# Second expert layer: every expert over every token, or tokens sorted by expert into 128-token tiles

**Profile.** One profiled execution on the slowest core, in us unless ns is written; L12 is line 12 of the kernel. 1 busy time (PEld: TensorE's weight loads), 2 busy tenths in 40 slices (PEclk: granted clock), 3 DMA queues, 4 the chain that ended last, 5 costly groups with the idle time before them and its releaser, 6 DMA issues.

```text
span 504.9 us, 8333 instructions
## 1 busy us (share of the span) xinstructions
PE 455.8 (90%) x2867; PEld 304.3 (60%) x2867; DVE 302.7 (60%) x847; ACT 269.0 (53%) x484; POOL 124.7 (25%) x154
## 2 busy tenths in 40 slices
PE   6978999889799999999999888899999987989970
PEld 6977889765344334437896773434534424879960
DVE  4645867467878888642443668888887742212223
ACT  4643555665457666865636225466565672125630
POOL 8472005005382111100100300111110032503461
PEclk9879999999989999979999989999999989799995
DMA  8777535017302000000002300420000007140004
GB/s 300 317 242 215 158 110 173 22 32 292 105 13 59 16 10 1 0 2 1 1 0 64 109 1 16 145 60 17 16 17 1 0 21 282 73 109 11 14 19 126
DMA packets 28320, 40.03 MB, mean 79 GB/s; under 512 B 3877, under 2 KB 19872, under 8 KB 27768
## 3 DMA queue, kind: packets, MB, share of 16 engines
q1 hardware_dynamic: 26088, 35.54, 21.4%
q0 software_dynamic: 2192, 3.97, 2.5%
HBM read 27.40 MB, written 13.39 MB: 81 GB/s over the span
## 4 chain that ended last, share of the span: by engine, by line
PE 66%; DVE 15%; ACT 6%; DMA 4%; issue 4%; POOL 2%; DVEq 1%; SPq 0%; POOLq 0%; ACTq 0%
PE PS L532 12%; PE PS L566 11%; DVE mx L1391 7%; PE PS L806 6%; PE PS L551 4%; PE PS L705 4%; PE PS L427 4%; PE PS L846 4%; PE PS L837 3%; ACT wc_late L984 3%; DMA wa<-wa_dram 2%; PE PS L696 2%; PE PS L713 2%; PE PS L680 1%; PE PS L682 1%
## 5 line engine op out<-in xcount | busy, mean ns | idle before, releaser
L1391 DVE TENSOR_REDUCE mx<-PS 128x1 f32<-128x512 f32 x256 | 161.6, 684 | 37.2 <-PE PS L532 36.7
L984 ACT ACTIVATE wc_late<-PS 128x1024 f32<-128x1024 f32 x128 | 123.9, 1023 | 58.4 <-PE PS L551 58.3
L532 PE MATMUL PS<-Kp,Qs 128*128 128x512 f32 x256 | 96.8, 454 | 7.9 <-DVE mx L1391 5.7
L532 PEld LDWEIGHTS PS<-Kp,Qs 128*128 128x128 f32 x256 | 42.4, 189 | 74.0 <-issue 36.4
L566 PE MATMUL PS<-wc_late,v_c 128*16 128x512 f32 x512 | 70.5, 624 | 1.2 <-ACT wc_late L984 1.2
L1756 POOL CAST Kp<-Ks 32x512 fp32r<-32x512 f32 x48 | 29.1, 607 | 134.0 <-PE PS L551 87.8
L551 PE MATMUL PS<-Qm,Kp 32*128 32x512 f32 x256 | 35.7, 505 | 2.5 <-ACT wc_late L984 1.4
L1099 ACT ACTIVATE work<-PS,late 128x160 f32<-128x160 f32 x64 | 19.9, 397 | 33.0 <-PE PS L837 33.0
L1298 DVE SCALAR_TENSOR_TENSOR x_tok<-PS,cw,x_tok 128x128 f32<-128x128 f32 x64 | 18.0, 344 | 29.5 <-PE PS L806 29.5
L1074 ACT ACTIVATE work<-PS,late 128x512 f32<-128x512 f32 x32 | 20.3, 684 | 24.9 <-PE PS L682 24.9
L806 PEld LDWEIGHTS PS<-wb,work 128*128 128x128 f32 x256 | 32.5, 200 | 1.5 <-issue 0.5
(11 more groups left out here) (284 smaller groups left out, 704.1 us busy)
## 6 DMA issues: line engine op xcount, KB each, us to landing
wa<-wa_dram SPq DMA_DIRECT2D x8, 514.0 KB, 10.2
wa<-wc_dram SPq DMA_DIRECT2D x2, 2048.0 KB, 11.9
wc_late<-wc_dram SPq DMA_DIRECT2D x2, 2048.0 KB, 10.6
wb<-wb_dram SPq DMA_DIRECT2D x8, 256.0 KB
y_pairs<-work SPq DMA_DIRECT2D x28, 64.0 KB, 1.7
late<-late_dram SPq DMA_DIRECT2D x1, 1508.0 KB, 8.6
Ks<-k_parts SPq DMA_DIRECT2D x28, 48.0 KB
Qs<-q_parts SPq DMA_DIRECT2D x28, 48.0 KB
```

Of the source, the lines that this page charges most:

```text
L532: filled(mm(p, Qs[:, G % 3, qt * P:(qt + 1) * P], Kp[:, G % 3, j, :], start=True, stop=True), (L, "max", G, qt, j))
L984: A(E4[:, 2 * (i % 2) + jp, :, :], p, ACT.Exp, scale=float(HD[L]) ** -0.5).then_inc(taken[f"s{jp}"], 1)
L1391: V.reduce_max(mx[:, G % 2, qt, j:j + 1], p, AX.X).then_inc(taken[filled_at[key][0]], 1)
```

**Old kernel.**

| what | before |
|---|---|
| time, median of 3 | 504.1 us |
| the profiled execution's own time | 507.23 us |
| its span | 504.9 us |
| TensorE busy | 455.8 us (90%) |
| VectorE busy | 302.7 us (60%) |
| ScalarE busy | 269.0 us (53%) |
| GpSimd busy | 124.7 us (25%) |
| DMA moved | 40.03 MB |
| chain that ended last | PE 66%, DVE 15%, ACT 6%, DMA 4%, issue 4% |

**Reference program.**

```python
# second expert layer, D = 128, E = 8, TOPK = 2
mla_out = ao @ o_w + o_b
probs = jax.nn.softmax(mla_out @ router_w + router_b, axis=-1)
topw, topi = jax.lax.top_k(probs, TOPK)
topw = topw / (topw.sum(-1, keepdims=True) + 1e-08)
combine = jnp.sum(jax.nn.one_hot(topi, E, dtype=probs.dtype) * topw[..., None], axis=-2)
h1 = jnp.einsum('bsd,edf->ebsf', mla_out, w1) + b1[:, None, None, :]
h1 = jax.nn.gelu(h1, approximate=False)
h2 = jnp.einsum('ebsf,efd->ebsd', h1, w2) + b2[:, None, None, :]
moe_out = jnp.einsum('bse,ebsd->bsd', combine, h2)
return hs + 0.3 * moe_out
```

**Change tried.** The second expert layer is now sorted as the first one is. For each batch the routing is counted (`count_a` 2 and 3), places are computed, the rows of the attention's output are transposed to tokens (`mrow`) and scattered by GpSimd (`rows_out`). Each batch has 15 tiles of 128 rows, padding included (2 x 4 + 8 - 1); a tile takes fp32 products with its expert's weights from a ring of six, its 128 result rows are stored, and GpSimd gathers them (`results_back`); VectorE adds two weighted rows per token (`sum_b`). Batch 1's rows are scattered ahead of batch 0's gathers on GpSimd. Between the batches' tiles lie two loops without an item and 20 products whose result is not used (`keep_warm`). Batch 0's routing runs inside the first attention loop, batch 1's sums inside the second. Splitting the weights and activations into halves is gone. The ring and buffers lie where the first layer's weights were, so the last layer's weights for experts 0 to 7 are loaded once the sums are done, and those for 12 to 15 before the second loop's end. In the second attention three head groups of batch 0 and one of batch 1 have their queries and keys stacked on chip (before: one of batch 0).

```diff
 CD = 32
 FI = 0.3 * 0.7
-ON_CHIP = ((0, 0), (0, 1), (0, 2), (0, 4), (1, 0))
-SELECT = ((0, 0), (0, 1), (0, 2), (1, 0))
+ON_CHIP = tuple((L, G) for L in range(2) for G in (0, 1, 2, 4))
+NSEL = 3
+WB = 4 * MB // 2 + 2
+NTB = 2 * TPB + EB - 1
+NTG = NTA + (NTB, NTB)
+RINGB = 6
+GAP_B = 2
...
@@ -310,29 +322,45 @@
             G, kt = divmod(i, TPB)
             if place == 0:
-                return ({1: [("stackQ", 2)], 4: [("sum_a", 1, 0)], 8: [("stackQ", 4)]}.get(i, []) if L == 0 else []) + {2: [("turn", G - 1)] * (G > 0),
+                return ({1: [("stackQ", 2)], 4: [("sum_a", 1, 0)], 8: [("stackQ", 4)]},
+                        {4: [("sum_b", 1, 0)], 9: [("stackQ", 4)]})[L].get(i, []) + {2: [("turn", G - 1)] * (G > 0),
...
             out = ({4: [("sum_a", 1, 1)], 5: [("cT", 1)], 6: [("qk", 1, 0)], 7: [("stackK", 4)], 9: [("v", 1)]},
-                   {0: [("cT", 1)], 1: [("qk", 1, 0)], 2: [("qk", 1, 1)], 4: [("vsum", 0)], 9: [("tanh", 1)],
-                    10: [("coh", 1)], 13: [("v", 1)], 14: [("vsum", 1)]})[L].get(i, [])
...
+                   {1: [("vsum", 0)], 4: [("sum_b", 1, 1)], 5: [("cT", 1)], 6: [("qk", 1, 0)], 7: [("qk", 1, 1)],
+                    8: [("stackK", 4)], 10: [("tanh", 1)], 11: [("coh", 1)], 13: [("v", 1)], 14: [("vsum", 1)]})[L].get(i, [])
+            mid = NG * TPB
+            out += ({mid + 3: [("aoT", 0)], mid + 4: [("proj", 0)], mid + 5: [("mrow", 0), ("logits", 0)],
+                     mid + 7: [("count_a", 2)], mid + 9: [("gates_b", 0)], mid + 12: [("weightsT", 0), ("ring", 0), ("ring", 1)],
+                     mid + 13: [("bias", 0), ("ring", 2), ("ring", 3)], mid + 14: [("ring", 4), ("ring", 5)]},
+                    {mid + 5: [("aoT", 0)], mid + 6: [("proj", 0)], mid + 9: [("y", 0)],
+                     STEPS - 6: [("logits", 0)], STEPS - 4: [("count", 0)]})[L].get(i, [])
             return out
...
+        LATE_B = {(1, 0): [("turn", NGB - 1)], (2, 1): [("aoT", B - 1)], (4, 0): [("proj", B - 1)],
+                  (5, 0): [("mrow", B - 1), ("logits", B - 1)], (8, 0): [("count_a", 3)], (11, 0): [("gates_b", B - 1)],
+                  (12, 0): [("weightsT", B - 1)], (13, 0): [("bias", B - 1)]}
+        XP_B = {(2, 1): [("xp", 2, 1)], (6, 1): [("xp", 2, 2)], (10, 1): [("xp", 2, 3)], (16, 2): [("xp", 3, 0)],
+                (18, 1): [("xp", 3, 1)], (22, 1): [("xp", 3, 2)], (26, 1): [("xp", 3, 3)]}
+        NEXT_B = {(24, 0): [("sum_b", 0, None)], (24, 2): [("cT", 0)], (25, 2): [("qk", 0, 0)], (26, 0): [("qk", 0, 1)],
+                  (27, 0): [("stackK", 0), ("stackK2", 0)], (27, 2): [("stackQ", 0), ("stackK", 1)],
+                  (28, 0): [("stackQ", 1), ("v", 0)], (28, 2): [("max", 0, 0), ("max", 0, 1)],
+                  (29, 0): [("stackK", 2)], (29, 2): [("max", 1, 0), ("max", 1, 1)],
+                  (30, 0): [("stackQ", 2)], (30, 2): [("max", 2, 0), ("max", 2, 1)],
+                  (32, 0): [("max", 3, 0), ("max", 3, 1), ("tanh", 0)], (32, 2): [("place", 0), ("max", TPB, 0), ("coh", 0)],
+                  (33, 2): [("maxT", 0), ("max", TPB, 1)]}
+        def fill_jobs(n, place):
+            at = (n, place)
+            return [(0, k) for k in LATE_B.get(at, [])] + [(0, k) for k in XP_B.get(at, [])] + [(1, k) for k in NEXT_B.get(at, [])]
+        def item_b(n):
+            return n if 0 <= n < NTB else n - GAP_B if NTB + GAP_B <= n < 2 * NTB + GAP_B else None
...
+                def mrow(b):
+                    wait_taken(pe, ("mla", b))
+                    transposes(("mrow", b), spot("m0"), [mlaT[:, (b * TPB + t) * P:(b * TPB + t + 1) * P] for t in range(TPB)])
...
-            pe.wait_ge(wb_split, EB)
-            def b_h1(n):
-                b, e = divmod(n, EB)
-                pe.wait_ge(mla_split, b + 1)
-                p = claim(("b1", n), f"s{n % 2}")
-                m = slice(b * S, (b + 1) * S)
+            def b_h1(m):
+                g, i = 2 + m // NTB, m % NTB
+                pe.wait_ge(ring_set, sum(NTA) + m + 1)
+                wait_taken(pe, ("xp", g, i // 4))
+                p, w = claim(("b1", m), ("p2", "p3")[m % 2]), wb_ring[:, m % RINGB, :]
                 for c in range(2):
-                    last = split(p[:, c, :], [(wb_high[e], wb_low[e], slice(c * P, (c + 1) * P),
-                                               mla_high[:, m], mla_low[:, m])])
-                filled(last, ("b1", n))
-            def b_out(n):
-                e = n % EB
-                wait_taken(pe, ("b1", n))
-                hb = h1 if n % 2 == 0 else h2
-                p = claim(("b2", n), "m1" if n % 2 else "m0")
-                for t in range(TPB):
-                    for k in range(2):
-                        o = MB + k * P
-                        last = mm(p[:, t * P:(t + 1) * P], hb[:, k, t * P:(t + 1) * P], wb[:, e, o:o + P],
-                                  start=(k == 0), stop=(k == 1))
-                filled(last, ("b2", n))
+                    last = mm(p[:, c * P:(c + 1) * P], w[:, c * P:(c + 1) * P], xTb[:, xp_at(g, i), :], start=True, stop=True)
+                filled(last, ("b1", m))
+            def b_out(m):
+                wait_taken(pe, ("b1", m))
+                p, w = claim(("b2", m), ("p4", "p5")[m % 2]), wb_ring[:, m % RINGB, :]
+                for k in range(2):
+                    o = MB + k * P
+                    last = mm(p[:, 0:P], h1_a[:, m % 3, k, :], w[:, o:o + P], start=(k == 0), stop=(k == 1))
+                filled(last, ("b2", m))
             second = attention(1)
-            b_h1(0)
+            def fill_job(L, name, *at):
+                if name == "max":
+                    at = (*at, ("m1", "pv"))
+                (first, second)[L]["job"](name, *at)
             first["values"](STEPS - 1)
-            b_h1(1)
-            for n in range(NAB):
-                b_out(n)
-                for k in late_jobs.get(n, []):
-                    first["job"](*k)
-                first_of(1, n, 0, n + 1)
-                if n + 2 < NAB:
-                    b_h1(n + 2)
-                first_of(1, n, 1, n)
+            xp(2, 0)
+            for n in range(LOOPS_B):
+                for L, k in fill_jobs(n, 0):
+                    fill_job(L, *k)
+                if item_b(n - 2) is not None:
+                    b_out(item_b(n - 2))
+                for L, k in fill_jobs(n, 1):
+                    fill_job(L, *k)
+                if n == NTB + 1:
+                    keep_warm(20)
+                if item_b(n) is not None:
+                    b_h1(item_b(n))
+                for L, k in fill_jobs(n, 2):
...
+                wait_taken(pe, ("b2", m))
             second["main"]()
             second["job"]("logits", 1)
             second["job"]("count", 1)
...
+            def expert_b(m):
+                b, i = divmod(m, NTB)
+                return dve.value_load(expert_of[0:1, b, i:i + 1], min_val=0, max_val=EB - 1)
+            def ring_b(m, e):
+                if m >= RINGB:
+                    wait_full(dve, ("b2", m - RINGB))
+                V.tensor_copy(wb_ring[:, m % RINGB, :], wb[:, bass.ds(e, 1), :].rearrange("p a n -> p (a n)")
+                              ).then_inc(ring_set, 1)
...
+            def gates_b(b):
+                T = slice(b * TPB, (b + 1) * TPB)
+                dve.wait_ge(expd, 1 + b + 1)
+                link(V.reduce_sum(rsm[:, T], pr[:, T, 0:EB], AX.X))
+                link(V.reciprocal(rsm[:, T], rsm[:, T]))
+                link(V.tensor_tensor(pr[:, T, 0:2], pr[:, T, 0:2], wide(rsm[:, T], 2), ALU.mult))
+                link(V.tensor_tensor(rsm[:, T], pr[:, T, 0], pr[:, T, 1], ALU.add))
+                link(V.tensor_scalar(rsm[:, T], rsm[:, T], 1e-8, 1.0 / 0.3, ALU.add, ALU.mult))
+                link(V.reciprocal(rsm[:, T], rsm[:, T]))
+                for k in range(2):
+                    last = V.tensor_tensor(ga[:, k, T], pr[:, T, k], rsm[:, T], ALU.mult)
+                link(last)
+                V.tensor_tensor(cw[:, T, :], oh[:, 0, T, 0:EB], wide(ga[:, 0, T], EB), ALU.mult)
+                link(V.tensor_tensor(lg[:, T, 0:EB], oh[:, 1, T, 0:EB], wide(ga[:, 1, T], EB), ALU.mult))
+                V.tensor_tensor(cw[:, T, :], cw[:, T, :], lg[:, T, 0:EB], ALU.add).then_inc(cw_ready, 1)
+            def sum_b(b, part):
+                dve.wait_ge(y_got[2 + b], 16 * 2 * TPB)
+                tiles = range(TPB) if part is None else range(2 * part, 2 * part + 2)
+                for k in range(2):
+                    for t in tiles:
+                        T = b * TPB + t
+                        last = V.scalar_tensor_tensor(x1[:, T, :], back_b[b][:, t, k, :], ga[:, k, T:T + 1], x1[:, T, :],
+                                                      ALU.mult, ALU.add)
+                    if k == 0:
+                        link(last)
+                if part == 0:
+                    link(last)
+                else:
+                    last.then_inc(c1_ready, 1)
             def gates_a():
                 dve.wait_ge(expd, 1)
...
```

(140 more changed lines are left out.)

175 lines of the change are left out of this document (61 added, 114 removed).

**Forecast.** TensorE's work was taken to set the pace of the second expert layer's stage. 504.1 us, less 10 in the stage, plus 4 in the attention loops, less 1 for weights: about 497; predicted 497.5, 8 in 10 between 489 and 506.

**Effect.** Slower: a run takes 5.7% more time than it did.

The changed kernel takes 531.91 us (median of 10), the kernel before 502.34 us in the same runs: a ratio of 1.057, 95% interval 1.0537 to 1.0602. It is 29 us slower, where 6.6 us less was forecast.

The account below looks back on a forecast made before the run.

Parts of the forecast that it names:

- TensorE has work nearly all the time, so its work sets the pace.: Second expert layer's stage, 228.94 to 305.85 us: 77 us whose length TensorE's work was said to set.
- The forecast of the work itself: Second expert layer's stage: on TensorE's work alone it falls from 77 to about 65 us.
- Batch 0's tiles and the jobs between them last 22 us, and a gap of 9 us follows.: Second expert layer: batch 1's routing chain takes 31 us against 22; of the 9 us gap 5 were already counted, 4 more.
- Batch 0's gathers follow the scatters by 10 us and land just when they are asked for.: Second expert layer: gathers come 10 us after the scatters and land near tile 7 of batch 1, when asked for.
- The extra overlap of short tiles with the maxima may give 3 more.: Second expert layer's stage: short tiles overlapping the maxima may save 3 us beyond the 7 to 8 us.
- The attention loops, some 4 us together.: Both attention loops: batch 0's sorting and ring copies, batch 1's sums and one stacked group add some 4 us visible.
- The last layer's weights, at most 1 us: Last layer: its weights are asked for in more pieces and earlier, worth at most 1 us.
- The other side.: Batch 1's chain and the gathers queued behind it on GpSimd stay bare 10 us longer: 508 us; slower had 0.13.

Follow-up runs that it names:

- the two edits: Changed kernel plus one GpSimd wait: batch 0's second attention starts seven loops earlier without its expert sums, 49 unused products before remaining waits; 518.02 us, ratio 1.0263.

**Why the prediction was wrong.**

**The main cause.** The stage of the second expert layer is not limited by TensorE's work once the layer is sorted; it is limited by waits, and these also lower the clock. The change took some 16 us of products out of the stage (69.4 us busy before, 52.7 after at full speed) and put a chain of dependences in. TensorE's idle time in the stage rose from 4.9 to 22.8 us, and behind the waits its granted clock fell to 1.2 GHz (a mean of 0.84 over the stage). The profiled execution adds up: 52.7 us of work, 4.8 of the change's own unused products, 22.8 idle, and 70.3 - 57.5 = 12.8 us by which the lower clock stretched the products: 93.2 us, against 69.4 + 4.9 = 74.3 before.

Two runs bear on it. With 67 unused products put into the longest waits and no dependence changed, the time fell by 11 us (ratio to the kernel before 1.0338, from 1.0564) at a granted clock of 1.00 all through the stage: of the 28 us of loss, 11 are clock that the waits had cost. With every product of batch 1's tiles doubled, 13.4 us of work by the trace's 0.45 us per four, the time did not rise measurably (1.0577 to 1.0564); part of that work fell into waits, part was won back by a higher clock (0.88 to 0.77 over the stage).

Of the other 17 us the trace with the waits filled places 13. In the stage, at full clock, it takes 48.7 us from the start to the transposes of the second attention, where the dense kernel took 33.4: 31.0 for batch 0's tiles and the jobs between them, 4.6 for the unused products in the gap, 8.9 for batch 1's first tiles and 4.2 waiting for the gathered rows. Behind the transposes 6.4 us come back, so the stage is 8.9 us longer; the two attention loops are 1.9 and 2.4 longer.

The Trainium skill, TensorE: Matmul & The Clock Gate, section "What's actually happening", says that a gate passes half of the clock's pulses or all of them, by how busy the array has been, which gives 1.2 or 2.4 GHz. The traces agree: rows of four products took 1.06 or 0.61 us, and filling the waits removed the slow ones. Its section "Terms" prices the loss as slow time times the share of pulses withheld; by it, as an estimate, a mean of 0.84 over 93.16 us costs 14.9 us. The trace says 12.8, since some of the slow time was idle.

**"TensorE has work nearly all the time, so its work sets the pace."** This is the step that failed. It was true of the dense stage: 69.4 us busy of 74.3. It was carried over to a stage from which the work was being taken; there TensorE idled 22.8 us of 93.2 and ran the rest at a mean clock of 0.84. The forecast of the work itself held: 12 us less, unused products included, and the traces say 69.4 - 57.5 = 11.9.

**Batch 0's tiles and the jobs between them last 22 us, and a gap of 9 us follows.** They lasted 36.2 us (from 241.3 to the fill at 277.5), and 31.0 with the waits filled and the clock full: 9 us were mis-sized and 5 more were clock. Copying tiles out of PSUM, copying weights into the ring and computing batch 1's places are all VectorE's. While it did the places, from 256.5 to 259.6 us, no tile was copied out, and TensorE idled 3.3 us. For the gate weights, which wait on ScalarE for a table load of 1.28 us and an exponential and then on eleven short VectorE instructions, it idled 2.7 us more. In between, and to 277 us, it ran at half its clock. The prediction gave the places 4 us on a chain of their own and did not see that they stop the tiles.

The gap was 4.7 us and not 9, all of it filled by the 20 unused products, and it was not the routing chain that set it. GpSimd had issued the last scatter at 269.2 us; SyncE asked for the rows 9 us later, right behind the store of batch 0's last tile, because its program has that order:

```profile
268.27 0.97 POOL L1840 DMA_INDIRECT x_pairs<-work,put_a  x1 [0.30 <-issue]
278.45 2.08 SPq L1640 DMA_DIRECT2D wa<-x_pairs  x4
```
Whether loading the rows earlier shortens the stage was not run.

**Batch 0's gathers follow the scatters by 10 us and land just when they are asked for.** They do not follow the scatters, the last of which was issued by 269.2 us; they follow the store of batch 0's last tile. The chain of waits after the change:

```profile
278.09 1.52 DMA y_pairs<-work
...
289.75 3.43 DMA xT_yT<-y_pairs,put_a
293.20 1.15 DVE x_tok L1269 x4
```
From the last tile's store at 278.1 to the end of the sums at 295.5 pass 17.4 us, of which eight gathers are 10.2; batch 1's tiles fill 9 of them and TensorE idles 4.3. The last gather is issued in 1.0 us and its rows are there 3.4 us after its start. The Trainium skill, Perfetto Trace Analysis, section "DMA Instruction — SWDGE (GPSIMD)", says that the span shown for such an instruction ends with the descriptors and not with the data; this row agrees. How much of the loss is this latency was tried by starting the second attention without these sums: with nothing else changed the time fell by 5 us (ratio 1.0458, from 1.0564); with the waits already filled it fell by 3.8 us by the ratios (1.0263, from 1.0338), which lies within their intervals, and the stage in the trace by 2.5. So it is a source of idle time, and what it costs as a length of its own at full clock is not settled.

**"The extra overlap of short tiles with the maxima may give 3 more."** The opposite. From the transposes to the first score product the dense kernel took 40.9 us, with seven second parts (1.7 us each at full clock) and six first parts (1.4 us each) of dense experts inside. The sorted one, all waits filled and the clock full, still took 34.5 us with the work of about eight short tiles of 0.9 us. TensorE's busy time there fell by 12.8 us (36.0 to 23.2, the unused products left out), and only 6.4 us came back. Projection, split on ScalarE and VectorE, stacking, copies and some 20 maxima on VectorE (12.15 us for 19 of them) follow one another, and dense products had hidden their waits at no cost.

**The attention loops, some 4 us together.** Right in size: 1.9 and 2.4 us more in the run with the waits filled (114.5 and 115.3 us, before 112.6 and 112.9), though the loop before also held the first split products of the dense layer (228.94 to 230.53 us). **The last layer's weights, at most 1 us:** nothing was seen of it; from the second loop's end to the end of the span pass 86.2 us before and 86.3 after.

**The other side.** The prediction's strongest way to a slower result was 10 us of bare chain and 508 us. It named the right chain, but without its cost in clock and with only one of its places.

**What stays open.** With the waits filled, the kernel is still 3.4% (17 us) slower than before: 9 us in the stage and 4 in the loops by the trace. The other 4 are not seen there because the trace of the kernel before is of an execution 5 us above its median (507.23 to 502.34). Leaving out batch 1's count on top of the two edits took 1.4 us by the ratios, within the intervals. The 12 us that this last kernel still lost (515.43 us, the kernel before in the same runs 503.13) were not taken apart by runs. Neither an order of the jobs made anew for short tiles nor an earlier load of batch 1's rows was tried.

**What to carry to other kernels.**

Before work is taken out of a stage, ask what else its length could be: list the chain of dependences with the work away, engine by engine, and see which jobs' waits the work had hidden. Twice the same work, or the waits filled with useless products, are one run each: the first tells whether the amount of work sets the time, the second what the waits cost in clock. Read the granted clock with both, since here the doubled work raised it and so hid part of its own cost. Look also at the order of an in-order queue: a load can stand behind stores that it does not depend on. Work that becomes sorted brings routing, scatter, gather and sums; they want other work of the same size beside them, and an engine that both routes and drains tiles stops the tiles while it routes.

**What had not been expected of the hardware.**

A wait of 3.3 us on TensorE, with rows of ordinary work on both sides, was followed by 16.7 us at 1.2 GHz (260.8 to 277.5 us, a mean granted clock of 0.52), with a further wait of 2.7 us inside; rows of four products went from 0.61 to 1.06 us. In the run with fewer unused products between the batches, a wait of 1.97 us behind 2.07 us of them was followed by slow rows too (1.09 us). With the waits filled, 17.5 us of useless products made the kernel 11 us faster, and its four times lay within 518.02 to 519.79 us, where those of the same kernel without them were spread from 527.97 to 536.81.
